# Adding the attention scores to their bias table in two halves of heads instead of one piece

**Profiler page.** The page is one execution under the profiler, slowest core; times in us unless marked ns, Lnnn a source line. Parts: engine busy times, 40 slices in busy tenths (PEclk is TensorE's granted clock), DMA queues, the critical chain, the costliest instruction groups (busy, mean ns, idle before and its releaser), DMA issues.

```text
span 507.4 us, 15827 instructions; the slowest of 8 cores (504.9 to 507.4 us)
## 1 busy us (share of the span) xinstructions
PE 480.9 (95%) x6888; PEld 356.9 (70%) x6888; DVE 462.5 (91%) x679; ACT 457.0 (90%) x750; POOL 312.2 (62%) x208
## 2 busy tenths in 40 slices
PE   6967899999999999999999999999999999999886
PEld 6655677777777777777777777777777777777653
DVE  6899999999999999999999999999999999986621
ACT  3425999999999999999999999999999999999974
POOL 4136677767766676667666676667666676665530
PEclk9695999999999999999999999999999999999999
DMA  7350121222211221222211221222211220000000
GB/s 177 108 187 5 60 93 62 79 79 80 77 44 55 79 92 63 80 79 78 79 34 62 81 93 62 78 79 79 73 33 70 80 92 1 19 19 18 17 17 33
DMA packets 18692, 34.21 MB, mean 67 GB/s; under 512 B 1803, under 2 KB 16830, under 8 KB 18622
## 3 DMA queue, kind: packets, MB, share of 16 engines
q1 hardware_dynamic: 18622, 33.19, 19.8%
HBM read 26.68 MB, written 6.43 MB: 65 GB/s over the span
## 4 chain that ended last, share of the span: by engine, by line
PE 59%; DVE 16%; ACT 14%; POOL 4%; issue 4%; DMA 1%; SPq 0%; POOLq 0%; ACTq 0%; DVEq 0%
PE ps_all L924 5%; ACT L539 5%; PE ps_all L972 5%; PE ps_all L978 4%; DVE acc L661 4%; PE ps_all L890 4%; ACT prob_t L490 3%; PE ps_all L903 3%; PE ps_all L899 3%; PE ps_all L1026 3%; PE ps_all L982 3%; PE ps_all L986 3%; PE ps_all L1037 3%; ACT prob_t L484 3%; PE ps_all L1030 3%
## 5 line engine op out<-in xcount | busy, mean ns | idle before, releaser
L661 DVE SCALAR_TENSOR_TENSOR acc<-x_in,columns_sb,acc 128x392 f32<-128x392 f32 (+1 forms) x192 | 134.7, 702 | 1.5
L361 POOL TENSOR_TENSOR prob<-soft,inv_den 128x784 f32<-128x784 f32 x32 | 56.6, 1770 | 75.8 <-DVE inv_den L745 75.8
L345 POOL TENSOR_TENSOR y_r<-y,y_r 128x392 fp32r<-128x392 f32 x32 | 33.5, 1047 | 75.3 <-ACT y_r L447 75.3
L890 PEld LDWEIGHTS ps_all<-late_sb,prob 113*128 113x128 f32 x512 | 53.5, 143 | 19.9 <-issue 6.7
L890 PE MATMUL ps_all<-late_sb,prob 113*128 113x113 f32 x512 | 63.4, 268 | 3.1 <-POOL prob L366 1.8
L366 POOL TENSOR_TENSOR prob<-soft,inv_den 128x784 f32<-128x784 f32 x32 | 55.4, 1731 | 13.8 <-DVE inv_den L755 13.8
L349 POOL TENSOR_TENSOR soft<-soft,neg_max 128x784 f32<-128x784 f32 x32 | 57.9, 1810 | 4.0 <-DVE neg_max L729 4.0
L724 DVE TENSOR_TENSOR soft<-ps_all,table 128x1568 f32<-128x1568 f32 x32 | 57.3, 1790 | 1.9 <-PE ps_all L880 1.8
L354 POOL TENSOR_TENSOR soft<-soft,neg_max 128x784 f32<-128x784 f32 x32 | 57.9, 1808 | 0.0
L371 POOL TENSOR_TENSOR z_r<-z,z_r 128x392 fp32r<-128x392 f32 x32 | 42.4, 1324 | 10.6 <-ACT z_r L512 10.6
L542 ACT ACT_TABLE_LOAD x32 | 41.1, 1283 | 0.6
(11 more groups left out here) (147 smaller groups left out, 1324.6 us busy)
## 6 DMA issues: line engine op xcount, KB each, us to landing
x_in<-in_x SPq DMA_DIRECT2D x28, 756.0 KB, 5.4
out_y<-y_out SPq DMA_DIRECT2D x32, 196.0 KB, 1.9
x_in<-in_x SPq DMA_DIRECT2D x4, 924.0 KB, 6.0
late_sb<-in_late SPq DMA_DIRECT2D x1, 640.0 KB, 5.0
qkv_centre_sb<-in_qkv_centre SPq DMA_DIRECT2D x1, 256.0 KB, 7.6
wmask<-in_win_mask SPq DMA_DIRECT2D x1, 196.0 KB, 11.6
bias_q<-rel_rows SPq DMA_DIRECT2D x7, 10.7 KB
bias_q<-bias_q SPq DMA_DIRECT2D x1, 75.0 KB
```

Of the source, the lines that this page charges most:

```text
L361: pool.tensor_tensor(prob[:, n % 2, 0 * ROWS_H:1 * ROWS_H, 0:N], half_of_soft(n, 0), per_row(inv_den, 0), ALU.mult).then_inc(prob_ready[0], 1)
L661: return dve.scalar_tensor_tensor(out=sums, in0=src(dy, dx), scalar=scale, in1=sums, op0=ALU.mult, op1=ALU.add)
L890: ins = pe.transpose(to[:, p * 128:p * 128 + QUERIES], prob[0:QUERIES, n % 2, m:m + 2, :].rearrange("q e k -> q (e k)"), ident[0:QUERIES, ...
```

**Starting point.**

| what | value |
|---|---|
| median of 3 runs | 508.49 us (508.33 to 508.81) |
| profiled execution, span of its slowest core | 507.4 us |
| spans of the 8 cores | 504.9 to 507.4 us |
| mean granted TensorE clock, by core | 0.973 to 0.983 |
| TensorE busy | 480.9 us (95%) |
| VectorE busy | 462.5 us (91%) |
| ScalarE busy | 457.0 us (90%) |
| GpSimd busy | 312.2 us (62%) |
| the addition, L724, 32 times | 57.3 us, mean 1790 ns |
| chain that ended last, by engine | TensorE 59%, VectorE 16%, ScalarE 14%, GpSimd 4% |

**Task.**

```python
x = depthwise_conv3x3(x)                  # centre tap is 0, plus the residual x
y = roll(layernorm(x), (-3, -3))          # windows of 7x7 tokens, 49 tokens each
q, k, v = split(window(y) @ qkv_w.T)      # 8 heads of 16
attn = einsum('bhnd,bhmd->bhnm', q, k) * scale
attn = attn + bias[None] + mask           # bias by relative position and head
attn = softmax(attn, axis=-1)
x = x + roll_back(attn @ v @ proj_w.T + proj_b)
x = x + gelu(layernorm(x) @ fc1_w.T + fc1_b) @ fc2_w.T + fc2_b
```

**Patch.** The addition is split into two instructions of half the heads each, with a semaphore each. In VectorE's order the two additions stand one behind the other, then come the first maxima, and the last tap of the convolution comes behind these, where it stood between addition and first maxima. TensorE waits for the second half where it waited for the whole.

```diff
-            def add_table(n):
+            def add_table_0(n):
                 if n == 0:
                     dve.wait_ge(table_ready, 1)
                 dve.wait_ge(s_mm, n + 1)
                 if n == PER - 1:
                     dve.wait_ge(edge_table_ready, PAIRS)
-                dve.tensor_tensor(soft[:, n % SOFTS, :, :], all_scores(),
-                                  table[:, int(n % PER == PER - 1), :, :], ALU.add).then_inc(biased, 1)
+                dve.tensor_tensor(soft[:, n % SOFTS, 0:HALF, :], ps_s[:, 0:HALF, 0:TOK],
+                                  table[:, int(n % PER == PER - 1), 0:HALF, :], ALU.add).then_inc(biased[0], 1)
+
+            def add_table_1(n):
+                dve.tensor_tensor(soft[:, n % SOFTS, HALF:GROUPS, :], ps_s[:, HALF:GROUPS, 0:TOK],
+                                  table[:, int(n % PER == PER - 1), HALF:GROUPS, :], ALU.add).then_inc(biased[1], 1)

             def maxima_0(n):
-                dve.wait_ge(biased, n + 1)
+                dve.wait_ge(biased[0], n + 1)
...
             def maxima_1(n):
+                dve.wait_ge(biased[1], n + 1)
...
                 on(tap_6, t - 2)
-                on(add_table, t - 4)
+                on(add_table_0, t - 4)
+                on(add_table_1, t - 4)
+                on(maxima_0, t - 4)
                 on(tap_7, t - 2)
-                on(maxima_0, t - 4)
                 on(tap_0, t - 1)
                 on(maxima_1, t - 4)
...
             def product_q(n):
                 pe.wait_ge(y_hi, n + 1)
-                after(pe, biased, n)
+                after(pe, biased[1], n)
...
             def prob_by_v(n):
                 pe.wait_ge(pt_ready[1], n + 1)
-                after(pe, biased, n + 2)
+                after(pe, biased[1], n + 2)
```

More of the change, by code:

```diff
@@ L182, in build @@
         y_ready = sem("y_ready")
-        biased = sem("biased")
+        biased = [sem(f"biased{h}") for h in range(2)]
         max_ready = [sem(f"max_ready{h}") for h in range(2)]
@@ L668, in tap @@
                 return ins
-            def all_scores():
-                return ps_s[:, :, 0:TOK]
             def tap_0(n):
@@ L815, in _ @@
             tap_6(2)
-            add_table(0)
+            add_table_0(0)
+            add_table_1(0)
+            maxima_0(0)
             tap_7(2)
-            maxima_0(0)
             tap_0(3)
```

**Effect.** Slower: a run takes 1.5% more time than it did.

The changed kernel takes 516.31 us (undisturbed runs 516.09 to 517.11) against 508.49 us before (508.33 to 509.1), a ratio of 1.015 with a 95% interval of 1.0137 to 1.0162: 7.8 us slower. One run of 574.49 us, in which four cores had a granted clock near 0.81, is left out of the comparison.

The account below looks back on a forecast made before the run. Ordinary steps of 14.25 us were bound through TensorE and ScalarE with VectorE nearly full, four larger-strip steps by VectorE. 28 x 0.02 + 4 x 0.18 = 1.3 us slower gave 509.8 us, range 508.0 to 512.3.

Parts of the forecast that it names:

- 0.2 us more for the overlapping part: Last tap on VectorE, moved to about 263.67 into GpSimd's low part: estimated to take 0.2 us longer where they overlap.
- four VectorE-bound steps of 14.96 us: Steps with a larger strip, where VectorE itself is the chain: each to grow by 0.06 to 0.3 us, summed as 0.18.
- the 28 steps that grow by 0.02: Ordinary steps of 14.25 us, chain through TensorE and ScalarE: entered in the sum as 28 x 0.02 us.
- Earlier first maxima: First maxima on VectorE end 0.5 us earlier; buys nothing in an ordinary step, as GpSimd turns to them only at 264.99.
- The extra instruction: Addition on VectorE as two halves of about 0.97 us each: the pair costs some 0.06 us more than the whole.
- Ordinary steps: Steps of 14.25 us with the chain through TensorE and ScalarE: each to grow by 0 to 0.1 us.
- 0.26 us of added work against 0.24 of slack: VectorE in each step: 0.26 us added, against waits of about 0.24 us in a step.
- The 0.13 us of slack ahead of the second residual: VectorE's wait before the residual at 259.29: 0.13 us of the about 0.24 us of waits in a step.
- The other side: Where VectorE runs late, earlier maxima let GpSimd and ScalarE catch up, less contention with taps: 507.2 us; chance of faster 0.12.

**Why the prediction was wrong.**

The prediction said 509.8 us, slower by a little; the kernel took 516.31, against 508.49 before. The direction held, the size did not.

**The main cause.** A tap of the convolution that VectorE begins while a GpSimd operation runs does not run slower beside it: it stands until that operation has ended. In the traces of both kernels' slowest cores every tap of 392 elements begun at least 0.05 us behind a GpSimd operation's start and as much ahead of its end, 151 of them, ended 0.41 to 0.44 us after that end. Moving the last tap behind the first maxima puts it 1.0 us later. In the four strips with a larger tap (edge strips), whose last tap is written in two pieces, both pieces now land on GpSimd operations and take 2.77 us instead of 0.74. In the kernel before, the chain of waits had passed from VectorE to GpSimd and TensorE by this point; now it stays on VectorE, there and in the ordinary steps (16% of the chain before, 80% now). Of the 7.2 us lost between the first and the last addition, 4.8 lie at the edge strips, 1.9 in the first steps of the kernel and 0.5 in the ordinary ones. With the old order put back in these four steps alone the kernel took 512.5 us; with the new order kept and GpSimd made to wait until the last tap was done it took 512.8 us, and the pieces 0.74. The Trainium skill's page "SBUF — State Buffer", section "Who interferes with whom", states the rule: a VectorE instruction with two SBUF inputs contends with a GpSimd instruction that reads SBUF, as an exclusive lock for a whole instruction. The traces agree: the taps, with two SBUF inputs, end a fixed time behind GpSimd wherever they began, and the reductions and the additions from PSUM, with one SBUF input each, stayed at 0.96 us beside GpSimd.

**The step that failed: "0.2 us more for the overlapping part".** The prediction had a tap of 1.31 us beside GpSimd and one of 0.62 alone, took the first for a rate, and gave the last tap in its new place 0.2 us for the part that would overlap. The 1.31 were a wait: the tap began at 264.15, GpSimd's operation (the low part of y) ended at 265.03, and 0.43 us later the tap was done. Where the last tap does meet GpSimd, the two pieces lose 2.03 us together, not 0.2. With a wait the question is not how long two operations overlap but which begins first. In an ordinary step the last tap is 0.3 us ahead, so it costs itself nothing and delays the low part by 0.17 us, which passes 0.09 us on to the tap behind it, the first of the next strip.

**The edge strips were costed in the wrong step.** The prediction gave 0.06 to 0.3 us to each of four VectorE-bound steps of 14.96 us, 0.7 us in all. That is the distance that begins at the addition at 318.01, and it grew by 0.12 us, as said. But the two pieces of the last tap stand in the distance behind it, of 13.94 us, and this one was counted among the 28 steps that grow by 0.02. It grew by 1.36 us, three times, and by 0.28 the fourth time. The position of the low part in that very step was in the trace, 0.15 us behind the end of the two pieces. So the edge strips cost 4.8 us, where the sum had 0.8.

**The fill, the first steps before every stage has a strip, was left out.** Earlier first maxima were judged to buy nothing, since GpSimd was busy with the low part. That is so in ordinary steps. In the first step with scores GpSimd was idle and waited for just these maxima: it began the subtraction at 33.72 us, and the first tap, dispatched at 34.09, was held to 35.95 and took 1.86 us in place of 0.62; the second maxima behind it came late, their subtraction too, and the next tap took 1.95 us:

```profile
33.56 0.62 DVE L665 SCALAR_TENSOR_TENSOR x<-x_in,columns_sb,acc 128x392 f32<-128x392 f32 x1
34.09 1.86 DVE L658 SCALAR_TENSOR_TENSOR acc<-x_in,columns_sb 128x392 f32<-128x392 f32 x1
35.88 0.95 DVE L735 TENSOR_REDUCE neg_max<-soft 128x16 f32<-128x784 f32 x1
...
36.89 1.95 DVE L661 SCALAR_TENSOR_TENSOR acc<-x_in,columns_sb,acc 128x392 f32<-128x392 f32 x1
...
33.72 1.81 POOL L349 TENSOR_TENSOR soft<-soft,neg_max 128x784 f32<-128x784 f32 x1 [1.59 <-DVE neg_max L730]
36.91 1.50 POOL L354 TENSOR_TENSOR soft<-soft,neg_max 128x784 f32<-128x784 f32 x1 [1.38 <-DVE neg_max L735]
```

In the kernel before, the same first tap was 0.17 us ahead of that subtraction:

```profile
34.20 0.62 DVE L658 SCALAR_TENSOR_TENSOR acc<-x_in,columns_sb 128x392 f32<-128x392 f32 x1
...
34.37 1.81 POOL L349 TENSOR_TENSOR soft<-soft,neg_max 128x784 f32<-128x784 f32 x1 [2.07 <-DVE neg_max L729]
```

The first step with scores lost 1.5 us by this and the next two 0.4 on the slowest core; with the old order in the first two steps of scores as well as in the edge steps, the kernel was at 510.6 us.

**The extra instruction: right.** A half of the addition was put at 0.97 us and the pair at 0.06 more than the whole; halves took 0.96. With the halves and the old place of the last tap the kernel took 508.8 us against 508.9, so VectorE's slack took that up.

**Ordinary steps: within the term given (0 to 0.1 us), in part by luck.** They grew by 0.03, and VectorE is now their chain. The term set 0.26 us of added work against 0.24 of slack, and neither holds. The 0.2 us for the last tap did not come; the pair of halves and the longer first tap add 0.06 and 0.09. And the slack took up only 0.12 of these 0.15. The 0.13 us of slack ahead of the second residual lie ahead of a tap that waits for GpSimd's second product anyway: that product ended at 308.44 and the tap at 308.85, 0.41 us later, and in the kernel before these were 260.60 and 261.04. Coming earlier to that tap gains nothing. That this pins the step at 14.28 us is read from the trace and was not tried alone.

**The other side**, a gain from less contention between taps and GpSimd where VectorE runs late, is there but small: behind the two held pieces the next two taps took 0.61 us each in place of 0.80 and 0.98, which gives back 0.56 of 2.03 us.

**What to carry to other kernels.**

Before an operation with two SBUF inputs is moved on VectorE, put the GpSimd operations of every kind of step beside its new place, the rare step and the fill too, and ask which of the two begins first. Its time beside GpSimd is the rest of the GpSimd operation plus its own work, so a shift of some tenths can cost a microsecond or nothing, and two short pieces can be held twice. Where both begin within some hundredths of each other, cores that run the same program can come out differently (15.24 against 14.28 us here). Such a place is best given to an operation with one SBUF input, here a reduction, or GpSimd's start is tied to the end of the tap.

**What the runs showed of the hardware.**

- The pieces dispatched 0.06 us after GpSimd's start were held for the rest of its 1.03 us. A tap whose record starts 0.02 us ahead of GpSimd's can go either way: it was held at 36.89 against 36.91 (1.95 us) and at 63.57 against 63.59 (1.47 us), and not at 65.07 against 65.09 (0.61 us). A tap 0.16 us ahead (33.56 against 33.72) was not held. The Trainium skill, "SBUF — State Buffer", section "Who interferes with whom", has issue order decide who blocks; these records agree but for those hundredths.
- It works in the other direction too: when the tap is first, GpSimd's low part is held, 1.20 us in place of 1.03 with the tap 0.31 us ahead, and 1.48 us with it 0.02 us ahead.
- A reduction directly behind the addition that it reads began 0.04 us after that one's end (312.33 against 312.29), where independent neighbours overlap by 0.09 us: 0.13 us a step. With the second half of the addition between the two, the reduction overlapped its neighbour by 0.08 us (339.91 against 339.99).
